# A gated state-space block with a ternary feed-forward gate: a reordered opening, and VectorE in place of ScalarE for the copies of the transposed inputs

## The chip, the cores and the metric
One core of one Trainium2 chip runs the whole program. The metric is the device time of one execution in microseconds (us); the median of several runs is compared. TensorE is called PE, VectorE DVE, ScalarE ACT, GpSimd POOL and SyncE SP, as in the profile.

## The reference
x has shape (2, 2048, 256). With H = 32 heads, N = 128 states and a layer-normed xn:

```python
p = xn @ Wx                                   # 256 -> N (B), N (C), H (delta bias)
delta = softplus(delta_bias[..., :, None] + B[..., None, :])
h_t = exp(delta_t * A) * h_(t-1) + delta_t**2  # for each head and state, along the sequence
y = einsum(h, C) over the states
s = ((y[..., None] + xn_heads * Dp) * sigmoid(xn @ Wg + bg)) @ Wo
g = silu(xn @ ternary(Wf).T + bf)             # ternary(Wf) = clip(round(Wf / mean|Wf|), -1, 1) * mean|Wf|
out = x + s * g
```

## The kernel before, in words
The 4096 tokens are cut into four segments of 1024 columns; a **unit** is one head of one segment (a 128 x 1024 tile, states on the partitions), a **group** is eight heads, so a segment is four groups and the program sixteen (G = 0 to 15, unit U = 8 G + j). Every unit takes five steps on four engines:

- PE adds the head's delta bias to the B projection in one of two PSUM slots (`unit_z`, two matmuls, line 813; the weights are a selector tile `sel` of 32 x 128 columns);
- ACT takes the softplus into `da` (line 334);
- ACT, DVE or POOL squares it into `hs` (lines 343, 613, 276; `on_pool` and `on_dve` say which heads go where, the rest is ACT's);
- ACT takes exp(A * delta) in place (`decay`, line 355), which needs the square done and its own semaphore count;
- DVE runs the scan over 1024 columns (line 629).

ACT works through each group as one phase of softplus and squares and one phase of decays, with a table load between them (line 434 ahead of softplus, line 454 ahead of the decays). In iteration G it makes the units of group G + 1 while DVE scans those of group G. PE's iteration G starts with `y_half` (line 836), the contraction of group G - 1 with C; then come the gate, the bias matmuls of group G + 1 and the projections.

The inputs go another way, a tile T of 256 tokens at a time. DVE takes the statistics (`p_stats`, line 506), POOL raises the variance to the power -1/2 (`p_rstd`, line 282), DVE norms (`p_norm`, line 525), PE transposes into the PSUM bank `g_ps` (`p_xt`, line 846), and ACT copies that bank to the ring `xnt` (`p_xnt`, line 368). PE then projects B, C and the delta bias (`p_db`, `project_c`); the delta bias is split in three bf16 parts, which DVE casts (`p_hi`, `p_mid`, `p_low`, line 530) while PE takes each part off the rest (`take`, line 866). Iteration G norms, transposes and copies tile G + 6. From G = 4 on the gate, the feed-forward part, the mix and the output of tile G - 4 are made as well. `gate` writes `g_ps`, and waits for the copy of tile G + 5 (`xnt_done`).

Every engine works through an order written out by hand, and waits on semaphores alone. Before the loop stands an **opening**: tiles 0 to 5 are normed, transposed, copied and projected (in pairs: `pair_db`, `pair_take`, `pair_hi`, `pair_mid`, `pair_low`, lines 680, 927, 933), the base of segment 0 is made (`z_base`, line 809, copied by `base_copy`, line 361), and group 0 is made on ACT in two halves of four units, each with its own pair of table loads (lines 418, 421). PE multiplies a tile of ones in it (`warm`, line 938). POOL's own order in the opening is: the powers of tiles 0 to 5, a memset of half of `c_seg` (line 302), the square of unit 0, the power of tile 6, the square of unit 4. DVE runs `p_stats` of tile 6 after scan 1 of group 0. The ternary weights, the diagonal of Dp and the bias rows are made by DVE in `setup(G, j)` after scan j of group G (lines 650 to 676).

Of the kernel before, what the change touches and what calls it, by code (L numbers as in the profile page):

```python
# [7 lines left out]
BF16 = mybir.dt.bfloat16  # L8
# [35 lines left out]
def program(nc, x, Wx, Wg, bg, Wo, A, Dp, Wf, bf, consts, out):  # L44
# [21 lines left out]
    with ExitStack() as ctx:  # L66
# [18 lines left out]
        sel = sb("sel", [P, H, P], BF16)  # L85
# [95 lines left out]
        def on_dve(G):  # L181
            return (1, 2, 3, 5) if G == 0 else (0, 1, 2, 3, 4, 5) if G == 1 else ()
# [26 lines left out]
        def _(sp):  # L209
# [119 lines left out]
        def _(act):  # L329
            def softplus(U, n=1):  # L330
                act.wait_ge(z_ready, U + n)
                if U >= SLOTS:
                    act.wait_ge(h_ready, U - SLOTS + n)
                nc.scalar.activation(da[:, U % SLOTS:U % SLOTS + n, :], z_ps[:, U % 2:U % 2 + n, :], ACT.Softplus  # L334
                                     ).then_inc(d_ready, n)

            def square(U, n=1):
                G, j = U // HG, U % HG
                act.wait_ge(d_ready, U + n)
# [3 lines left out]
                nc.scalar.activation(hs[:, G % 2, j:j + n, :], da[:, U % SLOTS:U % SLOTS + n, :], ACT.Square  # L343
                                     ).then_inc(b_act, n)
# [19 lines left out]
            def p_xnt(T, src=g_ps):  # L364
                act.wait_ge(xt_ready, T + 1)
                if T >= RING:
                    act.wait_ge(mix_ready, T - RING + 1)
# [26 lines left out]
            def selectors(c):  # L394
                heads = slice(H // 2 * c, H // 2 * c + H // 2)
                return nc.scalar.activation(sel[:, heads, :], cst[:, C_EYE + H // 2 * c:C_EYE + H // 2 * c + H // 2, None]
                                            .to_broadcast([P, H // 2, P]), ACT.Copy)

# [8 lines left out]
            selectors(0)  # L407
            selectors(1).then_inc(setup_a, 1)
# [733 lines left out]
```

## Time and profile before

| | us |
|---|---|
| median of 3 runs | 484.89 (483.83 to 488.01) |
| the profiled execution | 485.32 |
| its span, first to last instruction | 483.5 |
| ACT busy / DVE busy / PE busy / POOL busy in the span | 416.1 / 422.4 / 370.0 / 135.1 |

The profiled execution lies 0.43 us above the median, and 1.8 us of it lie outside the span. A busy share is an average over an opening, fifteen rounds of a loop and an end; it says little by itself.

### The profile page before, as it was taken

What the parts mean: (1) busy time and instruction counts of PE and PEld (TensorE: products, weight loads), DVE (VectorE), ACT (ScalarE), POOL (GpSimd) and SP (SyncE); (2) the same over time, 40 slices, a digit from 0 to 9 for tenths busy, and PEclk for the clock granted to TensorE, in tenths of its full rate; (3) what the DMA queues carried; (4) which work ended last, traced back from release to release, by engine and by line L of the source; (5) the groups of instructions that cost most, each with busy time, mean ns of one, the idle gap of its engine ahead of it and who ended that gap; (6) DMA issues with size and microseconds to landing.
All of it is one profiled execution on the core that took longest, in us unless ns stands there. A gap on an engine that the chain in (4) does not pass through costs nothing.

```text
span 483.5 us, 12498 instructions
## 1 busy us (share of the span) xinstructions
PE 370.0 (77%) x5351; PEld 246.9 (51%) x5351; DVE 422.4 (87%) x429; ACT 416.1 (86%) x438; POOL 135.1 (28%) x79
## 2 busy tenths in 40 slices
PE   7847562767766777788877878777888888888996
PEld 7316150344435354555645565654656555556685
DVE  5788999999799689997999899996969797988953
ACT  5197759999997999999899999999899999999110
POOL 4313033171518230312113121813131313112313
PEclk8969575576978599998999899989959999999999
DMA  6120000000000000010010101010101000010402
GB/s 196 55 69 0 22 3 0 23 3 22 3 22 3 23 1 23 3 44 24 24 43 5 43 3 45 3 43 2 46 0 46 1 26 22 17 30 3 152 26 87
DMA packets 14450, 14.60 MB, mean 30 GB/s; under 512 B 886, under 2 KB 14396, under 8 KB 14396
## 3 DMA queue, kind: packets, MB, share of 16 engines
q1 hardware_dynamic: 14096, 13.67, 9.0%
q8 instruction: 42, 0.69, 0.6%
q10 hardware_dynamic: 300, 0.15, 0.1%
q14 instruction: 12, 0.10, 0.1%
HBM read 9.62 MB, written 4.19 MB: 29 GB/s over the span
## 4 chain that ended last, share of the span: by engine, by line
ACT 33%; PE 26%; issue 21%; DVE 15%; POOL 2%; DMA 1%; ACTq 1%; SPq 0%; DVEq 0%; POOLq 0%
ACT da L334 12%; ACT da L355 10%; DVE hs L629 7%; ACT hs L343 5%; PE yg L836 5%; PE z_ps L813 3%; PE yg L873 3%; PE yg L881 3%; PE z_ps L809 2%; ACT L434 2%; POOL hs L276 2%; ACT L454 2%; PE ms L915 1%; DMA xe<-L_attn_x 1%; DVE dsp L530 1%
## 5 line engine op out<-in xcount | busy, mean ns | idle before, releaser
L629 DVE TENSOR_TENSOR_SCAN hs<-da,carry,hs 128x1024 f32<-128x1024 f32 x64 | 150.5, 2376 | 1.1 <-ACT da L355 1.1
L629 DVE TENSOR_TENSOR_SCAN hs<-da,hs 128x1024 f32<-128x1024 f32 x64 | 149.4, 2356 | 0.2
L355 ACT ACTIVATE da<-da,a_t 128x1024 f32<-128x1024 f32 x128 | 137.5, 1140 | 8.1 <-DVE hs L613 5.6
L334 ACT ACTIVATE da<-z_ps 128x1024 f32<-128x1024 f32 x128 | 128.7, 1032 | 12.6 <-PE z_ps L813 12.3
L276 POOL TENSOR_TENSOR hs<-da 128x1024 f32<-128x1024 f32 x32 | 75.7, 2372 | 209.9 <-DVE hs L629 140.4
L813 PE MATMUL z_ps<-dsp,sel 96*128 96x512 bf16 x256 | 85.7, 440 | 53.1 <-ACT da L334 49.3
L343 ACT ACTIVATE hs<-da 128x1024 f32<-128x1024 f32 x86 | 90.4, 1070 | 0.0
L836 PE MATMUL yg<-hs,c_seg 128*32 128x64 f32 x3968 | 66.6, 228 | 25.6 <-issue 18.2
L836 PEld LDWEIGHTS yg<-hs,c_seg 128*32 128x32 f32 x3968 | 62.0, 115 | 35.2 <-issue 35.1
L813 PEld LDWEIGHTS z_ps<-dsp,sel 96*128 96x128 bf16 x256 | 20.5, 105 | 98.8 <-ACT da L334 83.0
L881 PE MATMUL yg<-xnt,wgn 128*128 128x256 f32 x128 | 36.4, 405 | 3.5 <-ACT sg L383 3.4
L288 POOL TENSOR_TENSOR xe<-xe,prod 128x512 f32<-128x512 f32 x12 | 17.2, 1434 | 67.6 <-DVE hs L629 56.0
L873 PE MATMUL yg<-wfn,xnt 128*128 128x256 f32 x96 | 30.8, 450 | 0.0
L530 DVE CAST dsp<-cd 96x256 bf16<-96x256 f32 x33 | 13.4, 406 | 19.1 <-PE cd L866 14.6
L282 POOL TENSOR_TENSOR rstd<-vpe,half 128x2 f32<-128x2 f32 x16 | 19.4, 1213 | 29.9 <-DVE vpe L515 20.5
L881 PEld LDWEIGHTS yg<-xnt,wgn 128*128 128x128 f32 x128 | 21.6, 189 | 9.1 <-ACT sg L383 4.0
L915 PE MATMUL ms<-wo,sg 128*128 128x256 f32 x96 | 24.4, 399 | 0.5 <-DVE sg L575 0.5
L873 PEld LDWEIGHTS yg<-wfn,xnt 128*128 128x128 f32 x96 | 20.0, 220 | 5.9 <-issue 1.2
L915 PEld LDWEIGHTS ms<-wo,sg 128*128 128x128 f32 x96 | 18.9, 198 | 4.5 <-DVE sg L575 0.7
L553 DVE SCALAR_TENSOR_TENSOR tt_f<-sg,yg 128x512 f32<-128x512 f32 x12 | 8.2, 679 | 14.0 <-ACT sg L383 13.9
L294 POOL COPY carry<-hs 128x8 f32<-128x8 f32 x8 | 13.5, 1691 | 24.5 <-DVE hs L629 24.5
L434 ACT ACT_TABLE_LOAD x15 | 19.2, 1283 | 0.3
(159 smaller groups left out, 466.5 us busy)
## 6 DMA issues: line engine op xcount, KB each, us to landing
xp<-L_attn_x SPq DMA_DIRECT2D x14, 256.0 KB, 2.7
xe<-L_attn_x SPq DMA_DIRECT2D x14, 256.0 KB, 2.7
out<-xe SPq DMA_DIRECT2D x12, 256.0 KB, 2.2
hs<-L_attn_x SPq DMA_DIRECT2D x1, 1024.0 KB, 6.0
out<-hs SPq DMA_DIRECT2D x4, 256.0 KB, 2.1
wx<-L_attn_Wx SPq DMA_DIRECT2D x1, 288.0 KB, 5.4
yy<-L_ffn_weight SPq DMA_DIRECT2D x1, 256.0 KB, 6.0
wgn<-L_attn_Wg SPq DMA_DIRECT2D x1, 256.0 KB, 3.2
```

What stands on the lines that cost most here:

```text
L276: nc.gpsimd.tensor_tensor(hs[:, G % 2, j, :], da[:, U % SLOTS, :], da[:, U % SLOTS, :], ALU.mult).then_inc(b_pool, 1)
L282: nc.gpsimd.tensor_tensor(rstd[:, q, :], vpe[:, q, :], half[:, :], ALU.pow).then_inc(rstd_done, 1)
L334: nc.scalar.activation(da[:, U % SLOTS:U % SLOTS + n, :], z_ps[:, U % 2:U % 2 + n, :], ACT.Softplus).then_inc(d_ready, n)
L343: nc.scalar.activation(hs[:, G % 2, j:j + n, :], da[:, U % SLOTS:U % SLOTS + n, :], ACT.Square).then_inc(b_act, n)
L355: nc.scalar.activation(da[:, U % SLOTS, :], da[:, U % SLOTS, :], ACT.Exp, scale=a_t[:, h:h + 1]).then_inc(a_ready, 1)
L434: nc.scalar.preload_act_table_set("softplus")
L629: nc.vector.tensor_tensor_scan(hs[:, G % 2, j, :], da[:, U % SLOTS, :], hs[:, G % 2, j, :], start, ALU.mult, ALU.add).then_inc(h_ready, 1)
L813: return nc.tensor.matmul(z_ps[:, U % 2, 512 * c:512 * c + 512], sel[0:K3, U % H, :], dsp[:, U // H % 2, 512 * c:512 * c + 512], start=Fal ...
L836: ins = nc.tensor.matmul(bank[BLK * c:BLK * c + BLK, at:at + YCOLS], c_seg[:, G // STEPS % 2, t0 // BLK, window:window + BLK], hs[:, G % 2 ...
L873: nc.tensor.matmul(dst, xnt[:, T % RING, c, P * t:P * t + P], wfn[:, c, :], start=(c == 0), stop=False)
L881: nc.tensor.matmul(dst, wgn[:, c, P * o:P * o + P], xnt[:, T % RING, c, :], start=(c == 0), stop=False)
L915: ins = nc.tensor.matmul(m[:, DM * t:DM * t + DM], src[:, c, P * t:P * t + P], wo[:, c, :], start=(c == 0), stop=(c == 1))
```

## The change
In the opening:

- SP issues the loads of x tiles 2 and 3 ahead of Wx.
- The selector tile `sel` goes, and the two ACT instructions of 2048 columns that made it. The weights of `unit_z` are one column of a 32-column tile `eye`, read 128 times (step 0).
- PE's filler matmuls of `warm` fall from 12 + 4 + 4 to 12 + 2, and PE's order is changed: the projection of the first pair comes ahead of the transposes of tile 3; all eight units of group 0, and units 8 and 9, come ahead of `project_c` of tiles 0 to 3; units 10 to 13 come behind the first `take` of tiles 4 and 5, units 14 and 15 behind the second.
- DVE: `less` moves behind `p_norm(2)`; `p_norm(4)` moves ahead of `pair_hi(1)`, `p_norm(5)` ahead of `pair_mid(1)`, `ternary_sum` ahead of `pair_low(1)`.
- ACT makes group 0 in one phase: eight softplus, one table load, eight decays, with the copies of tiles 4 and 5 behind the fourth.
- DVE squares heads 1, 2, 3, 5, 6, 7 of group 0 (before 1, 2, 3, 5) and 0 to 3 of group 1 (before 0 to 5); ACT squares heads 4 and 5 of group 1.

In the loop: the copy `p_xnt` of tiles 6 to 15 leaves ACT, where it stood between the decays of iteration T - 6, and stands on DVE behind the first scan of group T - 5 (in iterations 1 to 10). DVE's `setup` steps move from groups 0 and 2 to groups 1, 2 and 3, and PE's transposes of the ternary weights from iteration 1 to 3.

```diff
-            return (1, 2, 3, 5) if G == 0 else (0, 1, 2, 3, 4, 5) if G == 1 else ()
+            return (1, 2, 3, 5, 6, 7) if G == 0 else (0, 1, 2, 3) if G == 1 else ()
...
             load_p(1)
-            sp.dma_start(wx[:, :, :], Wx.rearrange("(c k) n -> k c n", k=P)).then_inc(w_in[1], 16)
             for T in (2, 3):
                 sp.dma_start(xe[:, T % 2, :, :], x_rows[:, TT * T:TT * T + TT, :]).then_inc(x_in[T % 2 + 2], 16)
+            sp.dma_start(wx[:, :, :], Wx.rearrange("(c k) n -> k c n", k=P)).then_inc(w_in[1], 16)
...
-            selectors(0)
-            selectors(1).then_inc(setup_a, 1)
+            nc.scalar.activation(eye[:, :], cst[:, C_EYE:C_EYE + H], ACT.Copy).then_inc(setup_a, 1)
...
-            for U in range(0, HG, 4):
-                if U > 0:
-                    nc.scalar.preload_act_table_set("softplus")
-                for j in range(4):
-                    softplus(U + j)
-                nc.scalar.preload_act_table_set("exp_and_others")
-                for j in range(4):
-                    if U + j in (5, 6):
-                        square(U + j + 1)
-                    decay(U + j)
-                if U == 0:
+            for j in range(HG):
+                softplus(j)
+            nc.scalar.preload_act_table_set("exp_and_others")
+            for j in range(HG):
+                decay(j)
+                if j == 3:
                     p_xnt(STEPS, xt_first[STEPS])
                     p_xnt(STEPS + 1, xt_first[STEPS + 1])
...
-                if Tx < GROUPS:
-                    p_xnt(Tx)
                 if more:
                     decay(U + 4)
...
+            def p_xnt(T):
+                dve.wait_ge(xt_ready, T + 1)
+                if T >= RING:
+                    dve.wait_ge(mix_ready, T - RING + 1)
+                nc.vector.tensor_copy(xnt[:, T % RING, :, :], g_ps.rearrange("p (a t) -> p a t", a=2)).then_inc(xnt_done, 1)
...
             pair_low(0)
+            p_norm(4)
             pair_hi(1)
-            p_norm(4)
+            p_norm(5)
             pair_mid(1)
-            p_norm(5)
+            ternary_sum()
             pair_low(1)
-            ternary_sum()
-            for U in (1, 2, 3):
-                square(U)
+            for j in on_dve(0):
+                square(j)
...
+                    if EARLY <= Tx - 1 < GROUPS and j == 0:
+                        p_xnt(Tx - 1)
...
-                return nc.tensor.matmul(z_ps[:, U % 2, 512 * c:512 * c + 512], sel[0:K3, U % H, :],
+                return nc.tensor.matmul(z_ps[:, U % 2, 512 * c:512 * c + 512], eye[0:K3, U % H, None].to_broadcast([K3, P]),
...
-            for U in range(4):
+            for U in range(HG):
                 unit_z(U)
...
             take(4, 0, proj_first[4])
             take(5, 0, proj_first[5])
+            for U in range(HG + 2, HG + 6):
+                unit_z(U)
             take(4, 1, proj_first[4])
             take(5, 1, proj_first[5])
```

## Rows read from the trace of the kernel before

**Rows 1.** Busy time by stretch: us, busy of each engine (instructions), PE clock, DMA.
```profile
24.81:50.55 25.74, 14.86 (x78) 10.29 (x76) 22.89 (x30) 22.88 (x23) 6.35 (x3) 0.77 0.09 30
50.55:78.26 27.71, 13.88 (x278) 7.44 (x278) 27.39 (x31) 19.22 (x19) 5.21 (x3) 0.62 0.04 11
78.26:340.83 262.57, 198.58 (x3116) 128.96 (x3120) 241.19 (x226) 257.42 (x271) 81.11 (x41) 0.88 0.06 19
```

**Rows 2.** The same view of iteration 9 alone.
```profile
288.72:314.52 25.80, 21.26 (x339) 14.68 (x339) 25.77 (x21) 25.74 (x27) 11.28 (x4) 1.00 0.08 23
```

**Rows 3.** ACT in time, first softplus to iteration 1: start, us, what, [idle before].
```profile
24.81 3.77 ACT L334 ACTIVATE da<-z_ps 128x1024 f32<-128x1024 f32 x4 [3.02 <-PE z_ps L813]
28.60 1.28 ACT L421 ACT_TABLE_LOAD   x1
29.90 4.26 ACT L355 ACTIVATE da<-da,a_t 128x1024 f32<-128x1024 f32 x4
...
41.12 1.94 ACT L334 ACTIVATE da<-z_ps 128x1024 f32<-128x1024 f32 x2 [2.75 <-PE z_ps L813]
...
69.34 4.27 ACT L355 ACTIVATE da<-da,a_t 128x1024 f32<-128x1024 f32 x4 [5.62 <-DVE hs L613]
73.51 0.57 ACT L368 ACTIVATE xnt<-yg 128x512 f32<-128x512 f32 x1
73.99 4.25 ACT L355 ACTIVATE da<-da,a_t 128x1024 f32<-128x1024 f32 x4
78.26 1.28 ACT L434 ACT_TABLE_LOAD   x1
```

**Rows 4.** DVE in time, opening and group 0.
```profile
7.85 0.75 DVE L506 BATCH_NORM_STATS2 stat<-xe 128x6 f32<-128x256 f32 x2 [0.90 <-DMA xe<-L_attn_x]
...
20.18 2.01 DVE L525 TENSOR_SCALAR da<-xp,mv,rstd 128x256 f32<-128x256 f32 x2
...
36.10 0.73 DVE L506 BATCH_NORM_STATS2 stat<-xp 128x6 f32<-128x256 f32 x2
...
37.22 2.29 DVE L629 TENSOR_TENSOR_SCAN hs<-da,hs 128x1024 f32<-128x1024 f32 x1
40.69 0.69 DVE L547 COPY c_seg<-ms 128x512 f32<-128x512 f32 x1 [1.17 <-PE yg L861]
...
61.55 2.09 DVE L666 TENSOR_SCALAR dp_diag<-cst,dp 128x128 f32<-128x128 f32 x2
...
67.71 6.90 DVE L613 TENSOR_TENSOR hs<-da 128x1024 f32<-128x1024 f32 x6
```

**Rows 5.** POOL in time, the same stretch.
```profile
19.07 2.66 POOL L302 MEMSET c_seg<- 128x3072 f32 x1
...
37.39 2.60 POOL L282 TENSOR_TENSOR rstd<-vpe,half 128x2 f32<-128x2 f32 x1 [9.58 <-DVE vpe L515]
39.96 1.89 POOL L276 TENSOR_TENSOR hs<-da 128x1024 f32<-128x1024 f32 x1
61.58 3.83 POOL L276 TENSOR_TENSOR hs<-da 128x1024 f32<-128x1024 f32 x2 [19.72 <-ACT da L334]
```

**Rows 6.** PE's clock at 10 us (view as Rows 1).
```profile
10.00:11.00 1.00, 1.00 (x7) 1.00 (x6) 0.97 (x4) 0.02 (x1) 0.00 (x0) 0.50 0.22 27
```

**Rows 7.** PE in time: the first pair's projection, and the gate of iteration 6.
```profile
12.79 1.88 PE L927 MATMUL cd<-xnt,wdb 128*96 128x512 f32 x4
...
207.53 1.13 PE L881 MATMUL yg<-xnt,wgn 128*128 128x256 f32 x4
```

**Rows 8.** DVE in time: the first scan of group 6, with what it follows into.
```profile
201.92 3.38 DVE L629 TENSOR_TENSOR_SCAN hs<-da,carry,hs 128x1024 f32<-128x1024 f32 x1
205.22 0.65 DVE L575 SCALAR_TENSOR_TENSOR sg<-sg,ms 128x512 f32<-128x512 f32 x1
```

**Rows 9.** What DVE waited for from 78 to 430 us: total, times, longest.
```profile
DVE dsp L530 <- PE cd L866: 14.6, 8, 3.2
```

**Rows 10.** The page's costliest groups: loads of `unit_z`'s weights.
```profile
L813 PEld LDWEIGHTS z_ps<-dsp,sel 96*128 96x128 bf16 x256 | 20.5, 105 | 98.8 <-ACT da L334 83.0
```

More of the change, by code:

```diff
@@ L84, in program @@
         mask = cst[:, C_MASK:C_MASK + SUB]
-        sel = sb("sel", [P, H, P], BF16)
+        eye = sb("eye", [P, H], BF16)
         wx = sb("wx", [P, 2, 2 * N + H])
@@ L329, in _, with softplus, square @@
         def _(act):
-            def softplus(U, n=1):
-                act.wait_ge(z_ready, U + n)
+            def softplus(U):
+                act.wait_ge(z_ready, U + 1)
                 if U >= SLOTS:
[L333 to L337, printed above, removed]
+                    act.wait_ge(h_ready, U - SLOTS + 1)
+                nc.scalar.activation(da[:, U % SLOTS, :], z_ps[:, U % 2, :], ACT.Softplus).then_inc(d_ready, 1)
+            def square(U):
                 G, j = U // HG, U % HG
-                act.wait_ge(d_ready, U + n)
+                act.wait_ge(d_ready, U + 1)
                 if G >= 2:
@@ L342, in square @@
                     act.wait_ge(carry_done, carries(G - 2))
-                nc.scalar.activation(hs[:, G % 2, j:j + n, :], da[:, U % SLOTS:U % SLOTS + n, :], ACT.Square
-                                     ).then_inc(b_act, n)
+                nc.scalar.activation(hs[:, G % 2, j, :], da[:, U % SLOTS, :], ACT.Square).then_inc(b_act, 1)
             def decay(U):
@@ L437, in _ @@
                         softplus(U + j)
+                        if j == 5:
+                            square(U + 4)
+                    square(U + 5)
                 elif more:
@@ L704, in _ @@
             p_norm(1)
-            dve.wait_ge(w_in[0], 16)
-            for r in range(2):
-                ins = nc.vector.tensor_scalar(less[:, r, :], ident[0:K3, 0:K3], cst[0:K3, C_KEEP + r:C_KEEP + r + 1], None,
-                                              ALU.mult)
             dve.wait_ge(w_in[1], 16)
@@ L714, in _ @@
             p_norm(2)
+            dve.wait_ge(w_in[0], 16)
+            for r in range(2):
+                ins = nc.vector.tensor_scalar(less[:, r, :], ident[0:K3, 0:K3], cst[0:K3, C_KEEP + r:C_KEEP + r + 1], None,
+                                              ALU.mult)
+            own(ins)
+            marks["less"] = vs[0]
             p_norm(3)
@@ L743, in _ @@
                         c_copy(2, 2, c_bank[1])
-                    if G == 0 and j == 3:
-                        square(5)
                     if G == 0 and j == 4:
@@ L751, in _ @@
                         p_mid(5, proj_first[5])
-                    if G == 0 and j == 6:
+                    if G == 0 and j == 7:
                         p_low(4, proj_first[4])
@@ L787, in _ @@
                 if G == 0:
-                    for U in range(HG, 2 * HG):
-                        if U % HG in on_dve(1):
-                            square(U)
+                    for j in on_dve(1):
+                        square(HG + j)
             TL = GROUPS - STEPS
@@ L934, in pair_take, with warm @@
                                  start=False, stop=True, skip_group_check=True).then_inc(less_ready, 2)
-            def warm(n):
+            def warm(n, fresh):
                 for q in range(n):
-                    nc.tensor.matmul(z_ps[:, 1, P * (q % 8):P * (q % 8) + P], ones[:, :], ones[:, :], start=(q % 4 == 0),
-                                     stop=(q % 4 == 3), skip_group_check=True)
+                    nc.tensor.matmul(z_ps[:, 1, P * (q % 8):P * (q % 8) + P], ones[:, :], ones[:, :],
+                                     start=fresh and q % 4 == 0, stop=True, skip_group_check=True)
             pe.wait_ge(setup_v, marks["ones"])
-            warm(12)
+            warm(12, True)
             pe.wait_ge(w_in[0], 16)
@@ L988, in _ @@
                 p_db(T, proj_first[T]).then_inc(proj_ready, 1)
-            unit_z(8)
-            unit_z(9)
             take(4, 0, proj_first[4])
             take(5, 0, proj_first[5])
+            for U in range(HG + 2, HG + 6):
+                unit_z(U)
             take(4, 1, proj_first[4])
             take(5, 1, proj_first[5])
-            for U in range(HG + 2, 2 * HG):
-                unit_z(U)
+            unit_z(HG + 6)
+            unit_z(HG + 7)
             for G in range(GROUPS):
```

63 lines of the change are left out of this document (30 added, 33 removed).

## The prediction

> **What bounds the kernel now.** I read busy time by stretch first. From 78.26 to 340.83 us, ten iterations of the loop, ScalarE (ACT) is busy 257.42 of 262.57 us: it idles 5.2 us in ten rounds. VectorE (DVE) is busy 241.19, so it idles 21.4 [rows 1]. ACT sets the pace there, but DVE is close: in iteration 9 it is busy 25.77 of 25.80 us [rows 2]. The two stretches ahead of it look otherwise: ACT is busy 22.88 of 25.74 and 19.22 of 27.71 us [rows 1]. So I read that stretch next, engine by engine in order of time. From the first softplus at 24.81 to the first table load of iteration 1 at 78.26 ACT takes 53.45 us, and it stands still for 2.75 us on a PE that is late and for 5.62 us on DVE's squares of group 1 [rows 3], which begin only at 67.71, behind the 6.2 us of setup that start at 61.55 [rows 4]. From iteration 11 on nothing is changed.
>
> **The change, the opening on ACT.** I count from the new first softplus, called s.
> - Eight softplus at the old pace (3.79 us for four) are 7.6, the table load 1.30 from its start to the next instruction's, four decays 4.2 [rows 3]. Two copies of tiles 4 and 5 at 0.48, the step from 73.51 to 73.99 [rows 3], bring it to s + 14.1.
> - Decay 4 needs POOL's square of unit 4. That stands in POOL's order behind the power of tile 6, which needs DVE's statistics of tile 6, behind scan 1. DVE's first scan starts at s + 10.0, with decay 0 done. Two scans at 2.25 and the statistics, 1.12 (36.10 to 37.22) [rows 4], end at s + 15.6. The power then took 2.60, as long as the scan beside it, and the square 1.89 [rows 5]: s + 20.3. So ACT waits 6.2 us here. Before, this square was ready ahead of its decay.
> - Four decays (4.3), a table load, eight softplus (7.6), two squares of its own (1.07 each, taken like a decay) and a table load: s + 36.3. PE's order now holds units 10 to 13 behind the casts of tiles 4 and 5, which follow scan 4. By my count that scan ends at s + 24.7 and unit 10 is ready at s + 27.3, just ahead of its softplus; I allow 0.6 for pauses: s + 36.9.
> - DVE's last scan of group 0 ends at s + 32.7, its casts and copies at 34.0, and each of its four squares takes 1.15 [rows 4], so unit 8 is squared by s + 35.2. Then eight decays of group 1, 8.5 us [rows 3]: s + 45.4.
> - POOL's squares of units 14 and 15 now run beside DVE's squares. Before, the same two took 3.83 us [rows 5], beside DVE's setup, which stretched to 6.2 us. If every one of these microseconds delays DVE, it is 3.8; if they fall into DVE's PSUM copies, nothing. I take 1.0: the copies cover the first of the two. Iteration 1 starts at s + 46.4, against 53.45: **7.1 us sooner**.
>
> The new power-then-square wait gives back most of what the removed waits bring; the rest is two table loads (2.6) and one copy.
>
> Here the Trainium skill speaks of the same thing (SBUF — State Buffer, Who interferes with whom): a VectorE instruction with two SBUF inputs contends with a GpSimd instruction that reads SBUF, and whichever starts first holds the shared port pair to its end. That the power on two columns took a whole scan agrees; by that rule the two POOL squares hold DVE's squares back for whole instructions, which is the 3.8 us end.
>
> The skill's page ScalarE: Activation LUTs (What ACT_TABLE_LOAD costs) gives a switch 1283 ns and a drain of some 1380 ns behind it. By it two loads fewer would save 5.3 us, and the time would be 2.7 us lower; the trace shows the next ACT instruction 1.30 us after the load's start, so I take 2.6.
>
> **When s is.** Before, 24.81.
> - x tile 2 ahead of Wx: DVE waited 0.90 for it [rows 4]; with the next tiles following, I take 1.3 off. Wx comes later in turn, but by my count lands before its use. Bounds 0 and 1.3.
> - PE's clock: with the fillers of before it stood at 0.50 of full speed, the 1.2 GHz level, at 10 us [rows 6], and was back before the first pair's projection at 12.79, which took 1.88 [rows 7]. With 6 filler multiplications fewer PE stands idle around 10 us, so this projection may run at the low level: +1.9 at most, 0 at least. I take +1.7.
> - `ternary_sum` now stands between the last two casts: two 512-column instructions of 0.69 (priced as the copy) [rows 4], less the `take` that they run beside: +0.7, bounds 0 and 1.4.
> - The norm of tile 4 took 2.01 beside POOL's memset [rows 4, 5]. It stood ahead of `pair_mid(1)` and now stands ahead of `pair_hi(1)`, both on the same chain: 0, at most +1.3.
> - The selector tile's 2048-column copies go; the copy after them waited on PE all the same: 0.
> So s moves by +1.1 (bounds -1.3 and +4.6), and iteration 1 starts 6.0 us sooner.
>
> **The loop.** ACT gives up nine copies in this stretch, 9 x 0.48 = 4.3 us. DVE takes ten at 0.69, priced by its own copy of that shape out of PSUM [rows 4]: 6.9 us. To groups 1 to 3 come the moved setup steps: five 512-column instructions, 3.4 us at most by the same price, and the diagonal and rows, 6.2 us at most, but 2.3 when the 3.83 us of POOL beside them are gone [rows 4, 5]. Together 12.6. DVE's idle time falls with ACT's time, 21.4 - 4.3 = 17.1: there is room for all of it on average, with 4.5 us to spare, but not in each round (iteration 9 has none). So of the 4.3 us I take 2.5.
>
> What queues behind the copy: DVE's copy stands behind the group's first scan, and `gate` waits for it. In iteration 6 the scan starts at 201.92, the next step ends at 205.87 [rows 8]; the copy would end at 206.6, and the gate began at 207.53 [rows 7]. It is hidden by `y_half`, with 0.9 us in hand; both hang on the same last scan, so this margin doesn't shrink when DVE is late. `eye`: a weight load takes 105 ns [rows 10]; a step of 0 may cost nothing, or as much again; most loads end in a wait on ACT, so with two per round exposed it is 0 to 3 us. I take 0, since the load has the same columns and type.
>
> **Sum:** -6.0 - 2.5 = -8.5. From the profiled execution, 485.32, that is 476.8; the median of before lies 0.43 lower, so 476.4.
>
> **The rivals.**
> 1. *The gain of the loop is lost* (0.18). The opening holds, but DVE, fuller than before, starves POOL's squares or delays PE's takes, and ACT waits about as long as its nine copies took. For it: iteration 9. Against it: ACT waits for DVE nowhere in the loop now. 485 - 6 + 0 to 3: 479 to 482.
> 2. *The opening gives little* (0.12). s lies at its late end, or decay 4 waits longer than 6.2 us since POOL's power is started a scan later (2.3). The price is 3 to 6 us: 480 to 483.
> 3. *DVE becomes the bound* (0.10), the case on the other side. Of its 21.4 us idle, 14.6 were waits for PE's takes [rows 9], which come late in PE's order however fast ACT is. If these stay, 6.8 us take up the 12.6 new ones and the powers' stalls, up to 3.9 with the setup at its old length: +5.8 to +9.7 on the loop, which the opening's 6.0 doesn't pay back where s is late as well: 485 to 490, at the middle some 487. It decides from the point where DVE's idle time outside of these waits is used up.
>
> **How the numbers follow.** The forecast as it stands (opening and at least part of the loop) has 0.60; its own range is 472 to 480. The range reaches over rival 1 and 2, and on the lower side to s at its early end (2.4 sooner) with all 4.3 of the loop: 471 to 485. One per cent, 4.8 us, is about what a measurement of this kernel tells from no change. Faster by more (under 480.0): nearly all of the forecast, some of rivals 1 and 2: 0.66. Within it: 0.28. Slower: 0.06, the upper half of rival 3.
>
> **What would show it.** Right: ACT waits once for POOL's square, some 6 us, ahead of decay 4; eight softplus lie in a row; iteration 1 starts at about 72 us; the rounds 1 to 10 are 0.2 to 0.5 us shorter each; the gate doesn't wait for `xnt`. Wrong: the first softplus is later than 28 us; ACT waits for POOL or PE in several rounds; DVE without idle time in all rounds from 2 to 9, with ACT waiting.

## The result, and the profile after

The changed kernel runs in 0.9938 of the time before (95% interval 0.9913 to 0.9963): 3.0 us off. Its median is 483.27 us against 486.62 us of the kernel before, run beside it. The forecast was 8.5 us off. All differences in us below are made the same way: a kernel's ratio to the kernel before, run beside it, times 485.3. The profiled execution took 482.12 us, its span 480.3 us: 3.2 us less than the one before.

The first view is busy time by stretch, as [rows 1, 2]: first softplus to the second table load, from there to iteration 1, iterations 1 to 10, and iteration 9 alone.

```profile
27.16:52.02 24.86, 17.56 (x76) 10.93 (x74) 22.39 (x21) 18.50 (x20) 6.36 (x3) 0.77 0.00 1
52.02:74.98 22.96, 14.80 (x280) 7.91 (x280) 22.81 (x30) 20.82 (x20) 5.58 (x4) 0.63 0.04 13
74.98:336.91 261.93, 199.75 (x3102) 131.16 (x3105) 252.55 (x246) 253.50 (x262) 62.94 (x39) 0.87 0.06 19
285.27:310.60 25.33, 20.18 (x334) 13.92 (x335) 25.30 (x22) 25.27 (x26) 11.27 (x4) 1.00 0.08 23
```

The difference of 3.2 us falls into three parts. Iteration 1 starts at 74.98 instead of 78.26: 3.3 us sooner, where 6.0 were forecast. The ten iterations take 261.93 instead of 262.57: 0.6 us off, where 2.5 were forecast. What follows takes 0.7 us more, where nothing was forecast: PE's last contraction, which ran through before (2.29 us), now pauses for 1.03 us in its issue. In the loop ACT did lose its 3.9 us of work (257.42 to 253.50), but it now idles 8.4 us instead of 5.2; VectorE gained 11.4 us of work. The ten iterations didn't move together: iteration 3 is 2.9 us shorter (27.45 to 24.52), 4 and 6 are 1.5 and 1.8 us longer (to 27.65 and 28.59), and each of the others lies within 0.5 us of before.

ACT in time, which answers to [rows 3]:

```profile
27.16 7.84 ACT L334 ACTIVATE da<-z_ps 128x1024 f32<-128x1024 f32 x8 [2.40 <-PE z_ps L808]
35.02 1.28 ACT L408 ACT_TABLE_LOAD   x1
...
47.73 4.27 ACT L353 ACTIVATE da<-da,a_t 128x1024 f32<-128x1024 f32 x4 [6.19 <-POOL hs L276]
52.02 1.28 ACT L419 ACT_TABLE_LOAD   x1
...
67.39 7.58 ACT L353 ACTIVATE da<-da,a_t 128x1024 f32<-128x1024 f32 x7 [1.66 <-DVE hs L605]
74.98 1.28 ACT L419 ACT_TABLE_LOAD   x1
...
155.67 1.02 ACT L334 ACTIVATE da<-z_ps 128x1024 f32<-128x1024 f32 x1 [2.22 <-PE z_ps L808]
...
209.19 1.02 ACT L334 ACTIVATE da<-z_ps 128x1024 f32<-128x1024 f32 x1 [2.16 <-PE z_ps L808]
```

Eight softplus lie in a row, and the wait for POOL's square ahead of decay 4 is 6.19 us, as forecast. (The two matmuls of `unit_z` are called the unit's bias matmul from here on.) New in the loop are the last two lines: in iterations 4 and 6 the third softplus waits for its bias matmul. In all ACT waits 7.1 us for bias matmuls in the ten iterations, in six places. In the kernel before ACT's two long waits in the loop were these:

```profile
155.37 1.15 ACT L355 ACTIVATE da<-da,a_t 128x1024 f32<-128x1024 f32 x1 [2.45 <-POOL hs L276]
...
240.09 1.02 ACT L334 ACTIVATE da<-z_ps 128x1024 f32<-128x1024 f32 x1 [1.63 <-PE z_ps L813]
```

So the wait for a bias matmul was there before, in iteration 7. The wait for POOL's square, in iteration 3, is gone, and that is what made iteration 3 shorter.

What set the first softplus is in DVE, POOL and PE in time [rows 4, 5]:

```profile
18.56 2.49 DVE L511 TENSOR_SCALAR da<-xp,mv,rstd 128x256 f32<-128x256 f32 x2
20.97 0.68 DVE L670 CAST dsp<-yg 96x512 bf16<-96x512 f32 x1
```
```profile
17.93 2.66 POOL L302 MEMSET c_seg<- 128x3072 f32 x1
...
43.18 2.61 POOL L282 TENSOR_TENSOR rstd<-vpe,half 128x2 f32<-128x2 f32 x1 [13.02 <-DVE vpe L501]
45.75 1.89 POOL L276 TENSOR_TENSOR hs<-da 128x1024 f32<-128x1024 f32 x1
61.49 4.73 POOL L276 TENSOR_TENSOR hs<-da 128x1024 f32<-128x1024 f32 x2 [13.85 <-ACT da L334]
```
```profile
11.65 1.88 PE L922 MATMUL cd<-xnt,wdb 128*96 128x512 f32 x4
...
21.80 0.63 PE L928 MATMUL yg<-dsp,less 96*96 96x512 bf16 x1 [3.09 <-DVE dsp L670]
22.22 1.91 PE L804 MATMUL z_ps<-xnt,wx 128*128 128x512 f32 x2
...
26.06 1.91 PE L808 MATMUL z_ps<-dsp,eye 96*128 96x512 bf16 x4
```

The first pair's projection ran at the same speed as before, 1.88 us [rows 7], and came 1.1 us sooner. Then the norm of tile 4 stood 2.49 us beside POOL's memset, the cast of `pair_hi(1)` waited behind it, PE stood idle for 3.09 us, and what came next ran at half the clock: the bias matmuls of two units took 1.91 us, against 1.03 later. By stretch:

```profile
20.00:22.00 2.00, 0.20 (x1) 0.23 (x2) 2.00 (x5) 0.00 (x0) 0.59 (x1) 0.76 0.00 0
22.00:24.00 2.00, 2.00 (x4) 0.69 (x4) 1.73 (x4) 0.00 (x0) 0.00 (x0) 0.50 0.56 162
24.00:26.00 2.00, 2.00 (x10) 1.80 (x9) 1.23 (x2) 0.58 (x1) 0.00 (x0) 0.50 1.02 329
```

In the loop, the chain of waits (start, us, what) from the end of iteration 4 to iteration 6, cut to its long pieces:

```profile
167.62 0.39 PE cd L861
168.04 0.42 DVE dsp L522
...
172.96 3.38 DVE hs L621
176.34 0.58 DVE sg L567
176.92 0.60 DVE xnt L519
177.52 4.50 DVE hs L621 x2
...
198.87 0.60 DVE tt_f L545
199.57 6.50 PE yg L831 x256
206.07 1.06 PE yg L876 x4
...
208.62 0.55 PE z_ps L808 x2
```

Read it as a **ring**: PE's `take` releases VectorE's cast; VectorE then works almost without a gap for 31 us, the new copy among it; its last step releases `y_half` (L831), behind which stand the gate (L876) and the third bias matmul, for which ACT waits; ACT's later softplus in turn release the bias matmuls ahead of the next `take`. On the page of the profile, VectorE's share of the chain that ended last rose from 15% to 25%. Before, ACT's iteration 6 began 6.3 us after the start of `y_half`; now it begins 4.2 us after it. ACT needs the third bias matmul 3.2 us into its iteration (a table load and two softplus), so it had 7.4 us in hand, and `y_half`, gate and bias matmul took 6.50 + 2.55 + 0.55 = 9.6: the wait of 2.2 us.

### The profile page after: what moved, and what is told of

Read it like the earlier page. It is cut to its first block, busy times and chain, and to the rows that moved or that the text cites. A ratio compares the mean times of both kernels' runs of the same rounds, so it can differ in the third digit from the quotient of the medians.

```text
span 480.3 us, 12472 instructions
## 1 busy us (share of the span) xinstructions
PE 373.3 (78%) x5339; PEld 248.9 (52%) x5339; DVE 429.5 (89%) x439; ACT 405.8 (84%) x425; POOL 117.0 (24%) x79
## 3 DMA queue, kind: packets, MB, share of 16 engines
HBM read 9.62 MB, written 4.19 MB: 29 GB/s over the span
## 4 chain that ended last, share of the span: by engine, by line
PE 27%; DVE 25%; ACT 25%; issue 20%; DMA 1%; ACTq 1%; POOL 0%; DVEq 0%; POOLq 0%
DVE hs L621 17%; ACT da L334 10%; PE yg L831 7%; ACT da L353 7%; ACT hs L342 4%; PE yg L876 3%; PE yg L868 3%; PE z_ps L804 2%; PE z_ps L808 2%; DVE dsp L522 1%; PE ms L910 1%; ACT L442 1%; ACT L419 1%; DMA dp_in<-L_attn_Dp 1%; DVE stat L492 1%
## 5 line engine op out<-in xcount | busy, mean ns | idle before, releaser
L808 PE MATMUL z_ps<-dsp,eye 96*128 96x512 bf16 x256 | 85.1, 437 | 50.6 <-ACT da L334 46.6
L276 POOL TENSOR_TENSOR hs<-da 128x1024 f32<-128x1024 f32 x32 | 69.7, 2185 | 223.3 <-DVE hs L621 145.9
L831 PE MATMUL yg<-hs,c_seg 128*32 128x64 f32 x3968 | 70.8, 237 | 18.2 <-issue 12.6
L831 PEld LDWEIGHTS yg<-hs,c_seg 128*32 128x32 f32 x3968 | 66.6, 122 | 26.3 <-issue 26.1
L808 PEld LDWEIGHTS z_ps<-dsp,eye 96*128 96x128 bf16 x256 | 19.7, 104 | 97.4 <-ACT da L334 82.6
L876 PE MATMUL yg<-xnt,wgn 128*128 128x256 f32 x128 | 36.3, 405 | 3.8 <-ACT sg L379 3.4
L868 PE MATMUL yg<-wfn,xnt 128*128 128x256 f32 x96 | 29.0, 428 | 0.0
L876 PEld LDWEIGHTS yg<-xnt,wgn 128*128 128x128 f32 x128 | 21.7, 189 | 11.0 <-ACT sg L379 4.0
L910 PE MATMUL ms<-wo,sg 128*128 128x256 f32 x96 | 24.4, 399 | 0.4 <-DVE sg L567 0.4
L282 POOL TENSOR_TENSOR rstd<-vpe,half 128x2 f32<-128x2 f32 x16 | 15.3, 958 | 31.9 <-DVE vpe L501 22.8
L804 PE MATMUL z_ps<-xnt,wx 128*128 128x512 f32 x32 | 19.1, 734 | 3.1 <-ACT da L334 3.1
L868 PEld LDWEIGHTS yg<-wfn,xnt 128*128 128x128 f32 x96 | 18.7, 207 | 5.2 <-issue 0.7
L545 DVE SCALAR_TENSOR_TENSOR tt_f<-sg,yg 128x512 f32<-128x512 f32 x12 | 8.1, 678 | 14.6 <-ACT sg L379 14.6
L379 ACT ACTIVATE sg<-yg 128x1024 f32<-128x1024 f32 x12 | 12.3, 1024 | 8.7 <-PE yg L869 8.6
```

What stands on the lines that cost most here:

```text
L276: nc.gpsimd.tensor_tensor(hs[:, G % 2, j, :], da[:, U % SLOTS, :], da[:, U % SLOTS, :], ALU.mult).then_inc(b_pool, 1)
L804: return nc.tensor.matmul(z_ps[:, 0, 512 * c:512 * c + 512], wx[:, k, 0:N], xnt[:, first:first + 2, k, :], start=(k == 0), stop=(k == 1))
L808: return nc.tensor.matmul(z_ps[:, U % 2, 512 * c:512 * c + 512], eye[0:K3, U % H, None].to_broadcast([K3, P]), dsp[:, U // H % 2, 512 * c: ...
L831: ins = nc.tensor.matmul(bank[BLK * c:BLK * c + BLK, at:at + YCOLS], c_seg[:, G // STEPS % 2, t0 // BLK, window:window + BLK], hs[:, G % 2 ...
L868: nc.tensor.matmul(dst, xnt[:, T % RING, c, P * t:P * t + P], wfn[:, c, :], start=(c == 0), stop=False)
L876: nc.tensor.matmul(dst, wgn[:, c, P * o:P * o + P], xnt[:, T % RING, c, :], start=(c == 0), stop=False)
```

## The experiments

Letters in the expectations: V, VectorE's own work sets the time from its first squares on; S, the moved setup steps take VectorE's room; A, the path runs over ACT; L, and later R, the ring above; C, the ring through TensorE's clock.

**The halves alone.** `copy_alone` is the kernel before with only the copies moved, from ACT's order (the lines taken out) to VectorE's, behind the first scan:

```diff
-                if Tx < GROUPS:
-                    p_xnt(Tx)
...
+            def p_xnt(T):
+                dve.wait_ge(xt_ready, T + 1)
...
+                    if EARLY <= Tx - 1 < GROUPS and j == 0:
+                        p_xnt(Tx - 1)
```


> The kernel before with one edit: VectorE copies tiles 6 to 15, behind the first scan of group T - 5; the opening is the old one. Theory V (VectorE is the bound of the loop as soon as it takes the copies): ScalarE's nine copies, 4.3 us, are not gained; time within 1.5 us of before. Rival S (ScalarE still sets the pace, and the loss in the changed kernel comes from the moved setup steps): 2 to 4 us below before.

`opening_alone` is the changed kernel with these lines undone.

> The changed kernel with the copies of tiles 6 to 15 back on ScalarE; the new opening and the moved setup steps stay. Theory V: VectorE has 6.9 us less to do in the loop, so the 3.3 us that the opening won by iteration 1 are kept or grow: 3 to 5 us below before, no worse than the changed kernel. Rival S: the copies cost ScalarE 4.3 us again, so it comes out 2 to 4 us above the changed kernel, about level with before.

Measured: copies alone 0.9888 (0.985 to 0.9926), 5.4 us off; opening alone 0.9938 (0.991 to 0.9967), 3.0 us off; both together 3.0. V as I had it falls with the first run, and the halves don't add: behind the old opening the copies are worth 5 us, behind the new one nothing, with 1.9 of uncertainty. The copies alone even lie 2.4 us below both together, with 2.2 of uncertainty. Their profiled execution has a span of 479.8 us: iteration 1 began 0.5 us sooner than before and the ten iterations took 3.3 us less, of which 3.05 lie in iteration 3, where ACT no longer waits for POOL's square. Iterations 1 to 5 took 24.4 to 25.4 us, and ACT waited more than 0.3 us for a bias matmul only from iteration 6 on.

**The opening.** `memset_later` puts POOL's memset behind the square of unit 0; `square4_first` puts the square of unit 4 ahead of the power of tile 6; `both_pool` does both. The edit of `both_pool` against the changed kernel:

```diff
-            nc.gpsimd.memset(c_seg[:, 1, :, :], 0.0).then_inc(setup_p, 1)
             square(0)
-            p_rstd(EARLY)
             square(4)
+            nc.gpsimd.memset(c_seg[:, 1, :, :], 0.0).then_inc(setup_p, 1)
+            p_rstd(EARLY)
```


> The changed kernel with POOL's memset of the second half of c_seg behind the square of unit 0. The norm of tile 4 (2.49 us beside the memset, some 0.7 alone) and PE's gap of 3.1 us behind it should go, PE's clock should stay at its high level, and the first softplus should come at 24 to 25 us instead of 27.2. Theory V: the whole chain starts that much sooner, 2 to 3 us below the changed kernel. Rival: something else in the opening holds the first softplus (the ternary sum ahead of the last cast), less than 1 us.

> The changed kernel with POOL's square of unit 4 ahead of the power of tile 6. ScalarE's 6.2 us wait ahead of decay 4 should go. Theory V (VectorE works without a gap from its first squares on and sets when iteration 1 and the loop begin): the time stays within 1.5 us of the changed kernel, and ScalarE waits later instead, for unit 10 and for VectorE's squares of group 1. Rival A (as the prediction counted it, ScalarE's wait is on the path): 4 to 6 us below the changed kernel.

> The changed kernel with POOL's order in the opening altered: square of unit 0, square of unit 4, the memset of c_seg, then the power of tile 6. Theory V (VectorE sets the time from its first squares to iteration 10): what starts VectorE sooner comes out at the end, what only removes a wait of ACT does not. The first softplus at about 24 us and iteration 1 at about 72 us, 3 us sooner than in the changed kernel; most of it stays, 480 to 481.5 us. Rival A (the opening's gain is filled up by the loop, ACT and PE pace it): 482 to 484.

Measured: `memset_later` 0.9928 (0.9894 to 0.9962), 0.5 us below the changed kernel with 2.1 of uncertainty. That is in the range of the rival, but not for its reason, since the first softplus did move. Its profiled execution, 486.90 us, is one of its slowest. PE, DVE and ACT in time:

```profile
12.07 3.04 PE L922 MATMUL cd<-xnt,wdb 128*96 128x512 f32 x4
```
```profile
20.14 0.72 DVE L511 TENSOR_SCALAR da<-xp,mv,rstd 128x256 f32<-128x256 f32 x2
```
```profile
25.59 3.77 ACT L334 ACTIVATE da<-z_ps 128x1024 f32<-128x1024 f32 x4 [2.11 <-PE z_ps L808]
```

The norm took 0.72 us instead of 2.49 and PE kept its clock behind it, but in this execution the first pair's projection ran at half the clock for a part of its time (3.04 us instead of 1.88), and all that follows came some 1.6 us later for it. So the first softplus at 25.59, 1.6 sooner, doesn't show what the memset is worth. `both_pool`, with the memset behind both squares and that projection at its old speed, does:

```profile
23.88 7.44 ACT L334 ACTIVATE da<-z_ps 128x1024 f32<-128x1024 f32 x8 [2.11 <-PE z_ps L808]
```

That is 3.3 us sooner than in the changed kernel, and `split` (23.93) and `pool_gate_early` (23.95) agree. Iteration 1 of `memset_later` began at 73.64. `square4_first` 0.9959 (0.9926 to 0.9991): the 6.19 us wait was gone, and ACT waited 5.00 us for unit 10 instead; iteration 1 began at 74.99, as in the changed kernel. So that wait cost nothing in the end: PE's bias matmul of unit 10 hangs on VectorE's casts behind scan 4. `both_pool` 0.9913 (0.9883 to 0.9942): iteration 1 at 71.74, 3.2 us sooner. Its profiled execution keeps all of it (a span of 477.0 us against 480.3); over all executions 1.2 us are left, with 1.9 of uncertainty.

**VectorE's load in the loop.** `extra_after` adds a memset of 704 columns (0.645 us each in its trace) behind each of the ten copies; `setup_early` puts the setup steps and PE's transposes back into groups 0 and 2 and iteration 1; `tiny_copy` cuts six copies, those of tiles 10 to 15 (`RING` is 10), to one column of each half. The rest of these six tiles is left out: the ring keeps what older tiles left there. Here is a part of each edit, in this order:

```diff
+                        nc.vector.memset(spare[:, :], 0.0)
...
-                if (G, j) == (3, 3):
+                if (G, j) == (0, 7):
...
-                nc.vector.tensor_copy(xnt[:, T % RING, :, :], g_ps.rearrange("p (a t) -> p a t", a=2)).then_inc(xnt_done, 1)
+                n = STEP if T < RING else 1
+                nc.vector.tensor_copy(xnt[:, T % RING, :, 0:n], g_ps.rearrange("p (a t) -> p a t", a=2)[:, :, 0:n]).then_inc(xnt_done, 1)
```


> The changed kernel with a memset of 704 columns on VectorE, some 0.6 us, behind each of its ten copies. It writes a tile that nobody reads. Theories L and V: VectorE is out of room, so nearly all of the 6 us come out in the time, 3 to 6 us above the changed kernel. Rival S (ScalarE sets the pace and VectorE still has its room): under 1.5 us.

> The changed kernel with VectorE's setup steps (ternary weights, diagonal, bias rows, the copy of the ternary weights) and PE's transposes of them back in the groups where they stood before. Theory V: the same work at another place, iteration 1 starts 4 to 6 us later and the loop gets it back; time within 1.5 us of the changed kernel. Theory S (the steps moved into groups 2 and 3 are what costs VectorE its lead in the loop): iteration 1 later by as much, but iterations 4 to 8 without ScalarE's waits of 7 us in all, so 1 to 3 us below the changed kernel.

> The changed kernel with VectorE copying only one column of each half of tiles 10 to 15 (a copy of 2 columns instead of 512; the rest of the ring keeps older tiles, so the copying of these six tiles is left out). VectorE has about 6 x 0.6 = 3.6 us less to do in iterations 5 to 10, and ACT has none of it. V: the time falls by 2.5 to 4 us against the changed kernel. L (ACT's waits for PE's bias matmuls set the loop, VectorE's fill does not): less than 1.5 us.

Measured: `extra_after` 1.0005 (0.9977 to 1.0032): 6.5 us more work cost 3.3 us. `setup_early` 0.9957 (0.9917 to 0.9997): the first softplus came 1.6 us sooner (25.61), since PE's clock stayed up behind the norm of tile 4 in this execution, iteration 1 began 4.5 us later (79.50), the ten iterations took 257.8 instead of 261.9, and iteration 11 began within 0.4 us of the changed kernel; iteration 4 took 25.32 instead of 27.65 us. So with the new opening and the copies on VectorE, the steps moved into group 3 are what lengthened iteration 4, and the room that they left in the opening paid for it. Alone they don't do it: `opening_alone` has the same steps in group 3 and the copies on ACT, and its iteration 4 took 25.96 us; `copy_alone`, with the copies and the steps in their old place, took 25.32. It takes both. `tiny_copy` 0.9951 (0.9923 to 0.998): no gain. This falls against V. What VectorE waited for between 75 and 340 us, in the changed kernel and in this one:

```profile
DVE dsp L522 <- PE cd L861: 8.1, 7, 3.1
```
```profile
DVE dsp L523 <- PE cd L862: 10.6, 7, 3.4
```

The six copies fell from 0.68 to 0.15 us each, so some 3.2 us were taken off, not the 3.6 of the expectation, and 2.5 came back as waits for PE's takes [rows 9].

**The ring.** `gate_behind` puts the gate behind two bias matmuls in all iterations, `gate_early` in iterations 4 to 9 only. `fill_468` puts filler matmuls ahead of `y_half` in iterations 4, 6 and 8. First the edit of `gate_behind`, which moves the gate's own waits with it, then that of `fill_468`:

```diff
+                if more and G > 0:
+                    unit_z(U + 2)
+                    unit_z(U + 3)
                 if Te >= 0:
...
                     gate(Te, g_ps, gate_ready)
-                if more and G > 0:
-                    unit_z(U + 2)
-                    unit_z(U + 3)
...
+                    if G in (4, 6, 8):
+                        for q in range(8):
+                            nc.tensor.matmul(y_ps[:, P * (q % 4):P * (q % 4) + P], ident, ident, start=True, stop=True)
                     y_half(G - 1, 0, y_ps, 0)
```


> The changed kernel with one edit on PE: in every iteration the gate's matmuls stand behind the bias matmuls of units U + 2 and U + 3 instead of ahead of them. Theory L (what sets the loop is VectorE's lead: PE's contraction starts with VectorE's last scan of a group, and the contraction and the gate together end too late for ScalarE's third softplus of the iteration): ScalarE's waits for these units in iterations 4 to 8, 2.2, 0.5, 2.2, 1.6 and 0.4 us in the trace, shrink to under 2 us in all, and the time falls by 2 to 5 us against the changed kernel. Rival V (VectorE's work alone is the bound in these iterations): the waits move elsewhere, and the time stays within 1.5 us.

> The changed kernel with PE's gate behind unit_z(U+2) and unit_z(U+3) in iterations 4 to 9 only; from iteration 10 on it stands where it stood. With the gate behind them in all iterations, iterations 1 to 9 took 233.3 us instead of 235.6 and the later ones 3 us more each. Theory R (a ring: VectorE's last scan, PE's y_half and gate, the third softplus, PE's take, VectorE's casts, the rest of the scans; it sets the iterations in which both ACT and VectorE show idle time): the 2.3 us come without the loss, 480.5 to 481.5 us. V (VectorE's work alone): within 1 us of the changed kernel, 482.5 to 484.

> The changed kernel with eight filler multiplications of 128 columns (some 1.8 us at full clock) ahead of PE's y_half in iterations 4, 6 and 8, in the y bank, which y_half writes anew. In the changed kernel PE stood idle there for 1.05, 2.78 and 0.5 us, waiting for VectorE's last scan, and y_half then ran at half the clock: 5.51, 6.50 and 5.44 us, with ACT waiting 2.22, 2.16 and 0.40 us for the third bias matmul behind it. Theory C (the ring is long there because TensorE's clock falls while it waits for VectorE): y_half takes some 4 us in iteration 6 and the time falls by 1.5 to 3 us, 480 to 482. R without the clock (the work between the last scan and the third softplus is too long at any clock): the same time or up to 2 us more, 483 to 485.

Measured: `gate_behind` 1.0117 (1.0074 to 1.0161), 8.7 us above the changed kernel, where no theory had it. Iterations 1 to 9 took 233.3 instead of 235.6 us, with 0.3 us or less of VectorE's time idle in each; three of the four after that took 3.2 to 4.0 us more, and ACT waited 2.7 to 3.7 us for bias matmuls in them; the four together took 115.5 instead of 105.6. `gate_early` 0.99 (0.9865 to 0.9934): against the changed kernel 1.8 us off, with 2.1 of uncertainty. In its profiled execution iterations 1 to 9 took 233.3 us again, 2.3 less, and iterations 10 to 13 took 106.6, only 1.0 more than in the changed kernel. Yet its span is no shorter (480.9 against 480.3): what follows took 2.9 us more, 1.3 of it by longer pauses in the issue of PE's last contractions. So the 1.8 us rest on the times of all executions, not on this trace. Its iteration 6 decides between R and C. PE and ACT in time:

```profile
197.91 5.40 PE L831 MATMUL yg<-hs,c_seg 128*32 128x64 f32 x256 [3.37 <-DVE tt_f L545]
203.34 0.61 PE L808 MATMUL z_ps<-dsp,eye 96*128 96x512 bf16 x2
...
204.69 1.03 PE L876 MATMUL yg<-xnt,wgn 128*128 128x256 f32 x4
```
```profile
200.96 1.28 ACT L419 ACT_TABLE_LOAD   x1
202.25 2.85 ACT L334 ACTIVATE da<-z_ps 128x1024 f32<-128x1024 f32 x3
```

PE waited for VectorE even longer than in the changed kernel (3.37 against 2.78 us) and its clock fell all the same, but three softplus run without a gap. `y_half` was 1.1 us shorter here (5.40 against 6.50), which can't account for it: with the gate's 2.55 us still ahead of it, the third bias matmul would have ended at 203.31 + 2.55 + 0.55 = 206.4, by the changed kernel's durations, and ACT was ready for it at 204.1; that is an estimated wait of 2.3 us. So the gate between `y_half` and the third bias matmul cost ACT its 2.16 us. `fill_468` 1.003 (0.9996 to 1.0063): 4.5 us slower than the changed kernel, which neither theory had. My filler went to the wrong place: in iterations 6 and 8 it stood behind the wait for VectorE and put `y_half` off by 3.75 us and 3.54 us. So it doesn't test C there, but it tests R: iteration 6 took 30.80 instead of 28.59 us, and ACT's wait for the third bias matmul rose from 2.16 to 4.37 us, by the same 2.2. In iteration 4, where it ran without a wait ahead of it, `y_half` had the full clock and took 5.3 us with a pause of its issue, against 5.51 at half the clock in the changed kernel; `y_half` began later against ACT here, and ACT's wait rose from 2.22 to 3.14 us. C is not supported.

**Combinations.** `split` is `both_pool` with only tiles 6 to 9 copied by VectorE; `both_pool_act` and `pool_gate_early_act` have all copies on ACT; `pool_gate_early` is `both_pool` with `gate_early`, `all_pool_gate` with `gate_behind`; two repeat the cut of `tiny_copy`, and leave out what it leaves out.

> As the kernel with POOL's altered order, but only tiles 6 to 9 are copied by VectorE (iterations 1 to 4); tiles 10 to 15 are copied by ACT again, where they stood before. If neither engine alone sets the loop but the one that is fuller in a round (V with both engines near the bound), a division of the ten copies is at least as good as all on one: 478 to 480.5 us. If the copies' place makes no difference to the time: the same as with all ten on VectorE, within 1 us.

> As the kernel with POOL's altered order, with all ten copies on ACT, in their old place. V with ACT near the bound as well: the opening's 3 us stay in part, 479 to 481.5 us, equal within 1.5 us to the same kernel with the copies on VectorE. If the copies on VectorE are worth what they gave with the old opening (5 us): 484 to 486 us.

> The changed kernel with three edits: POOL's square of unit 4 ahead of the power of tile 6, POOL's memset behind both squares, and the gate's matmuls behind the bias matmuls of units U + 2 and U + 3. Theory L: the first softplus comes 1.6 us sooner and the loop loses its waits, 4 to 7 us below the changed kernel. Rival V: 1 to 2 us below.

> Gate_early with POOL's altered order in the opening (square 0, square 4, memset, power of tile 6), all copies on VectorE. If the two add: 2.3 us below the kernel with POOL's altered order alone, 478 to 479.5 us. If VectorE, which then has next to no idle time, takes the gain back: 480 to 482.

> The same with the ten copies on ACT, in their old place. In the kernel with POOL's altered order and the copies on ACT, ACT had 0.05 to 0.3 us idle in eight of ten iterations, and the third softplus waited in one of them by over 1 us: so the gate's place should give at most 1 us, 479 to 480.5 us. If it gives 2 us or more, the ring held this kernel as well.

> As gate_early, and VectorE copies one column of each half only of tiles 10 to 15 (the rest of these six copies is left out): some 3.6 us less work for VectorE in iterations 5 to 10. In the changed kernel as it is, this took nothing off the time. R: with the ring loosened VectorE's own work decides, and now the same cut is seen, 2 to 3 us below gate_early. If something else than the ring and VectorE holds the loop (ACT, or PE by itself): less than 1 us below gate_early.

> The same filler, and VectorE copies one column of each half only of tiles 10 to 15 (the rest of these six copies is left out). Without the filler, this cut of VectorE's work took nothing off the time. C, if the cut was lost to the clock that falls while PE waits: now 1.5 us or more below fill_468. If the cut is lost elsewhere: within 1 us of it.

| kernel | ratio to before | interval |
|---|---|---|
| split | 0.9911 | 0.9875 to 0.9948 |
| both_pool_act | 0.9899 | 0.9865 to 0.9933 |
| all_pool_gate | 1.0061 | 1.0026 to 1.0097 |
| pool_gate_early | 0.9863 | 0.9827 to 0.9900 |
| pool_gate_early_act | 1.0095 | 1.0061 to 1.0129 |
| gate_early_tiny | 0.9965 | 0.9929 to 1.0002 |
| fill_468_tiny | 1.0024 | 0.9990 to 1.0058 |

`pool_gate_early` is the fastest (median 479.12 us), 3.6 us below the changed kernel with 2.1 of uncertainty, and 2.4 below `both_pool` with 2.3; from `copy_alone`, which has the old opening, it is not set apart. Where the copies stand makes no measurable difference behind the new opening (`both_pool`, `split`, `both_pool_act`). With the gate moved it does, and the wrong way round: the lighter VectorE was slower in `gate_early_tiny` (by 3.2 us) and with the copies on ACT (by 9.5 against `both_pool_act`). My expectations missed both, as they did `all_pool_gate`, which came out 6.0 us above the changed kernel where 1 to 7 below were expected: its iterations 10, 12 and 13 took 28.8 to 30.0 us, against 26.0 to 26.3 in the changed kernel, the loss of `gate_behind` once more. `fill_468_tiny` lies 0.3 us below `fill_468`, where C wanted 1.5. The trace of `pool_gate_early_act` shows what happens in iteration 9, PE in time and ACT:

```profile
285.02 1.32 PE L833 MATMUL yg<-hs,c_seg 128*32 128x64 f32 x78 [1.21 <-issue]
290.52 1.95 PE L810 MATMUL z_ps<-dsp,eye 96*128 96x512 bf16 x4 [4.19 <-ACT da L334]
292.27 1.91 PE L878 MATMUL yg<-xnt,wgn 128*128 128x256 f32 x4
...
296.76 3.70 PE L912 MATMUL ms<-wo,sg 128*128 128x256 f32 x8
```
```profile
300.94 1.02 ACT L334 ACTIVATE da<-z_ps 128x1024 f32<-128x1024 f32 x1 [4.56 <-PE z_ps L810]
```

VectorE is early, so `y_half` is done early, and PE waits 4.19 us for ACT at a bias matmul with the gate queued behind it. Then the gate and the matmuls of line 912 run at half the clock (3.70 us, against 1.99 in `gate_early`), and the fifth bias matmul behind them is late for ACT. Iterations 5 and 6 show the same: PE waits 2.00 and 3.99 us for ACT, the first half of the gate takes 1.91 us, and ACT then waits 3.87 and 2.42 us. These three iterations took 4.0, 2.6 and 5.0 us more than in `both_pool_act`. That this is the cause is read from the traces; no run takes it away.

## Why the prediction was wrong, point by point

Of the 8.5 us forecast the span gave 3.2: 2.7 are missing in the opening, 1.9 in the loop, and 0.7 were lost behind it. The step that failed is the one from idle time to gain in the loop; in the opening the order was right, and two terms were mis-sized.

- **When s is** (+1.1 forecast, +2.35 measured). The norm of tile 4, which I put at "0, at most +1.3", was the term: with x sooner, it fell into POOL's memset whole, ahead of a cast that PE waited for, and PE's clock fell behind it. With the memset out of the way s comes 3.3 us sooner (`both_pool`, 23.88). Some 1.7 of it is the hold-up itself, since two executions of kernels with the same memset kept the clock behind that gap and had s at 25.60 (`gate_early`) and 25.61 (`setup_early`); up to 1.6 is the clock. I had the loss of the clock at the first pair's projection at +1.7. In the changed kernel's profile it cost nothing, and PE's clock at 10 us was even above that of [rows 6] (0.61), but that is luck: in 5 of the 18 profiled executions with the new opening this projection took 3.04 to 3.43 us instead of 1.88 (`memset_later`, `both_pool_act`, `extra_after`, `tiny_copy`, `gate_behind`), and the first cast behind it came at 15.2 to 15.3 instead of 13.4 to 13.6. So s is known from one execution of each kernel, and the same opening gives it between 25.6 and 27.9.
- **`ternary_sum` and x** were sized well: the cast behind `ternary_sum` came some 0.8 us later for it (+0.7 forecast), and x tile 2 came 1.1 us sooner (1.3 forecast).
- **The opening on ACT** (46.4 forecast, 47.82 measured). The order, the eight softplus and the 6.2 us wait came out. That this wait "gives back most" of the gain did not: `square4_first` removed it, and ACT waited 5.00 us later on instead. My sum has a slip: the terms behind s + 20.3 make 16.6, not 16.0, so 0.6 more from there on, and ACT began the decays of group 1 where the right sum has them, at s + 37.4. The rest is VectorE. Its last scan of group 0 ended at s + 34.4, not 32.7, because the norm of tile 6 and the statistics of tile 7 stand between the scans; it came to its squares at s + 35.7, where I had 34.0. Then POOL's two squares ran beside VectorE's, 4.73 us, and VectorE's four stretched to 6.71 where I had 4.6; I took 1.0 for that between 0 and 3.8. ACT waited 1.66 us for both together. By the rule of the Trainium skill (SBUF — State Buffer, Who interferes with whom) VectorE is held back for whole instructions; the 2.1 us of stretching lie between that end (3.8) and my 1.0.
- **The table loads**: the next instruction starts 1.29 us behind the start of a load (35.02 to 36.31), as I took it. The drain behind it that the Trainium skill states (ScalarE: Activation LUTs, What ACT_TABLE_LOAD costs) isn't to be seen.
- **The loop** (2.5 forecast, 0.6 measured): the step that failed. I counted VectorE's room as an average, 17.1 us for 12.6, and let ACT keep part of what it gave up. But ACT can't run ahead of VectorE's last scan by more than `y_half`, the gate and the third bias matmul allow. I saw that `y_half` hid the copy; I did not ask what the same `y_half` would do to ACT. In place of the copies, ACT waited 7.1 us for bias matmuls. Both VectorE's copies and its setup steps of group 3 were needed to lengthen iteration 4 already. And the one large gain, 2.9 us in iteration 3, where ACT had waited for POOL's square, is none of the copies as such: that wait is gone with the copies alone (24.40) and with the opening alone (25.14) too. Without iteration 3 the loop became 2.3 us longer.
- **Gate and eye**: right. The gate never waited for `xnt`; a weight load took 104 ns, against 105 [rows 10].
- **Rival 1** is what the loop did (its gain lost), with the price nearly right for the loop alone, but by another wait than I named: for the bias matmul behind the gate, not for POOL's squares. **Rival 2** came true in part: the opening gave 3.3 us, 2.7 less than forecast where its price was 3 to 6, with s late but within its bounds, and without a longer wait ahead of decay 4. **Rival 3**: VectorE came close to full (252.55 of 261.93 us), without the loop getting longer; my 5.8 to 9.7 us took each of its waits for takes as fixed, and 6.5 of the 14.6 us [rows 9] were used up. `tiny_copy` shows what remains true of it: a cut in VectorE's work turns into such waits.
- **The signs**: of those for "right", the wait of 6 us, the eight softplus and the gate came; iteration 1 at about 72 us (it was 74.98) and ten rounds each 0.2 to 0.5 us shorter did not. Of those for "wrong", ACT waiting for PE in several rounds came.

Open: why a lighter VectorE doesn't pay once the gate is moved, beyond the three iterations told of above, and why `gate_behind` loses in iterations 10, 12 and 13; how the gain of `copy_alone` divides between the old opening and the setup steps' old place; why POOL's square was late for ACT in iteration 3 of the kernel before; and what decides whether an execution keeps the clock in the opening.

## What to carry to other kernels

Where three engines hand a round to each other, busy time by stretch doesn't tell what freed time is worth; read for each hand-over how long the released engine could still have waited (here ACT's iterations 4 to 6, which began 6.3 to 9.9 us behind the start of `y_half` before and 3.2 to 4.7 us behind it after), and forecast the gain as no more than the smallest of them. When a step is put ahead of another on a chain, look up what ran beside it where it stood, and what will run beside it where it goes. Test two changes that use the same slack apart as well as together: here each alone was worth at least as much as both.

## What was not expected of the hardware

- The norm of two 128x256 halves took 2.49 us beside a POOL memset, which reads nothing, and 0.72 us without it (`memset_later`).
- `y_half`, 256 small matmuls with a weight load each, took 5.40 to 7.02 us where the clock stood at half for most of it (iterations 4, 6 and 8, and in `gate_early`). At full clock it took 5.1 to 5.4 us, and pauses of its issue of 1.0 to 1.4 us appear there; in iteration 6 of `fill_468`, where the clock rose midway and no pause appears, it took 4.50. So the clock alone doesn't tell its length. For the gate the clock was worth a factor of two (1.91 against 1.03 us for half of it).
- Executions with the same order of work up to there differed in the clock at the first pair's projection: 1.88 us in 13 of the 18 profiled executions with the new opening, 3.04 to 3.43 in the other five.
